# A feed-forward stage with its second products one step later, and the last norm's factor and residual taken in PSUM

## The chip, the cores and the metric

The kernel runs on one NeuronCore of a Trainium2 chip. The metric is the device time of one execution in microseconds, of which three runs are shown as a median. The engines are called PE (TensorE), DVE (VectorE), ACT (ScalarE), POOL (GpSimd) and SP (SyncE, which here only issues DMAs).

## The reference

Four graph layers follow one another on 50000 nodes of 128 features, each with a residual and a layer norm. The change touches the second half of the third layer, an attention layer, from its first inner norm to the norm behind its residual:

```python
attn = out.reshape(n, C) @ Wo + bo
residual = x
x1 = _layernorm(residual + attn, g1, b1)
ffn = jax.nn.gelu(x1 @ Wf1 + bf1, approximate=False) @ Wf2 + bf2
return _layernorm(x1 + ffn, g2, b2)
...
x = _layernorm(x + _L2_gnn_ref(x, edge_index, ...), axis=-1)
```

`Wf1` is 128 x 512 and `Wf2` 512 x 128. The kernel reads `residual + attn` as `sum_table` and `x` as `x_table`, and writes the outer norm's result as `x3`.

## The kernel before

The program is a row of stages, each between two barriers over all engines: the edge lists, their sort, the graph layers, and among them `ffn_pass` (line 1776), which is the feed-forward part above. It works on 98 blocks of 512 nodes, of which each partition holds four rows (`TB = 4`). All values are float32.

A block passes the engines like this. SP loads `a` (the sum) and `xb` (x). DVE takes the statistics of `a` (`stage_a1`: four BN_STATS, then four BN_AGGR), POOL makes the reciprocal root from the variance (`rstd_of(0, ...)`, an addition and a power on 128 x 4 values), DVE the offset -mean*rstd (`find_offset`), and ACT normalises `a` to `xn` in four pieces (`normal_x`). PE turns `xn` into columns (`turn_in`, four transpositions into `p_t`), and ACT takes them out with g1 and b1 as per-partition factor and bias (`take_x`, into `xt`). Then come, for each of four chunks of the hidden layer, a first product into one of two banks `p_h`, a gelu on ACT into `hidden` (`gelu`), and a second product that adds into `p_f` (`ffn` and `second`). DVE adds the bias bf2 and `xt` (`stage_a3`, into `yt`), PE turns `yt` back into rows (`turn_z`, into one of two banks `p_z`), and DVE takes their statistics (`stage_b1`). With POOL's root DVE then normalises `p_z` into `zn` (`normalise`, four operations, one per row of a partition), multiplies by g2 into `zg`, and adds x + b2 into `v` (`stage_b2`); x + b2 is made by POOL (`x_plus_b2`, into `xplus`). The last statistics, of `v`, the root, the offset and ACT's `normal_out` into `x3` are the outer norm, which SP stores.

What sets the order is `steps` (line 1267): each engine has a list of pairs (lag, function), and in step n it calls each function of its list, in the list's order, for block n - lag. So the list is the engine's instruction order, and semaphore waits inside the functions join the engines. The first and last steps are written out, those between run in a loop of four steps. `later(b, k)` is true where a block k earlier exists. The lags before are: SP 0, 2 and 8, DVE 0, 1, 4, 5 and 6, PE 3 and 4, ACT 2, 3, 4 and 7. On PE the whole of `ffn` for block n - 4 stands in one piece: a first product, the next first product, then in turn the second product of a chunk, which waits for that chunk's gelu of the same step, and a first product.

Of the kernel before, what the change touches and what calls it, by code (L numbers as in the profile page):

```python
# [17 lines left out]
ALU = mybir.AluOpType  # L18
ACT = mybir.ActivationFunctionType
# [4 lines left out]
P = 128  # L24
D = 128
N = 50000
E = 25000
TB = 4
BLK = TB * P
# [63 lines left out]
def later(b, lag=2):  # L93

    return not isinstance(b, int) or b >= lag
# [1680 lines left out]
def ffn_pass(nc, k, sum_table, x_table, store):  # L1776
# [3 lines left out]
    with phase(nc, "ffn") as (sb, ps, sem):  # L1780
        def two(name):
            return sb(name, [P, 2, BLK])

        a, xb = (sb(n, [P, 4, BLK]) for n in ("a", "xb"))
        xn, xt, yt, zn, zg, x3 = (two(n) for n in ("xn", "xt", "yt", "zn", "zg", "x3"))
        v = sb("v", [P, 4, BLK])
        hidden = sb("hidden", [P, 4, BLK])
        xplus = two("xplus")
        g2_block, b2_block = sb("g2_block", [P, BLK]), sb("b2_block", [P, BLK])
        stats = [sb(f"stats{i}", [P, 4, TB, 6]) for i in range(3)]  # L1790
        mv = [sb(f"mv{i}", [P, 4, TB, 2]) for i in range(3)]
        shifted, rstd = [sb(f"shifted{i}", [P, 4, TB]) for i in range(3)], [sb(f"rstd{i}", [P, 4, TB]) for i in range(3)]
        offset = [sb(f"offset{i}", [P, 4, TB]) for i in range(3)]
        p_t, p_h, p_f, p_z = ps("p_t", [P, 512]), ps("p_h", [P, 2, 512]), ps("p_f", [P, 512]), ps("p_z", [P, 2, 512])
        a_in, x_in = ([sem(f"{n}{s}") for s in range(4)] for n in ("a_in", "x_in"))
        u_stored = [sem(f"u_stored{s}") for s in range(2)]
        stats_done, aggr_done, shift_done, rstd_done = ([sem(f"{n}{i}") for i in range(3)] for n in ("stats_done", "aggr_done", "shift_done", "rstd_done"))
        offset_done = [sem(f"offset_done{i}") for i in range(3)]
        tiled, xn_done, turned, xt_ready, h_done, gelu_done, f_done, yt_done = (
            sem(n) for n in ("tiled", "xn_done", "turned", "xt_ready", "h_done", "gelu_done", "f_done", "yt_done"))  # L1800
        z_turned, zn_done, zg_done, xplus_done, v_done, x3_done = (
            sem(n) for n in ("z_turned", "zn_done", "zg_done", "xplus_done", "v_done", "x3_done"))
        block = nc.Block()
        block.__enter__()

        @block.sync
        def _(sp):
            def load(b, s, turn):  # L1810
                if later(b, 4):
                    sp.wait_ge(xn_done, b - 3)
                sp.dma_start(a[:, s, :].rearrange("p (j c) -> p j c", j=TB), block_rows(sum_table, b)).then_inc(a_in[s], 16)

            def load_x(b, s, turn):
                if later(b, 4):
                    sp.wait_ge(xplus_done, b - 3)
                sp.dma_start(xb[:, s, :].rearrange("p (j c) -> p j c", j=TB), block_rows(x_table, b)).then_inc(x_in[s], 16)

            def store_x3(b, s, turn):  # L1820
                sp.wait_ge(x3_done, b + 1)
                sp.dma_start(block_rows(store, b), x3[:, s % 2, :].rearrange("p (j c) -> p j c", j=TB)).then_inc(u_stored[s % 2], 16)

            steps(sp, [(0, load), (2, load_x), (8, store_x3)])
            for s in range(2):
                sp.wait_ge(u_stored[s], 16 * len(range(s, NODE_BLOCKS, 2)))

        @block.gpsimd
        def _(pool):
            def rstd_of(i, used):  # L1830
                def f(b, s, turn):
                    pool.wait_ge(aggr_done[i], b * TB + TB)
                    if later(b, 4):
                        pool.wait_ge(used, b - 3)
                    pool.tensor_tensor(shifted[i][:, s, :], mv[i][:, s, :, 1], k.eps[:, :], ALU.add).then_inc(shift_done[i], 1)  # L1835
                    pool.wait_ge(shift_done[i], b + 1)
                    pool.tensor_tensor(rstd[i][:, s, :], shifted[i][:, s, :], k.neg_half[:, :], ALU.pow).then_inc(rstd_done[i], 1)  # L1837
                return f

            def x_plus_b2(b, s, turn):  # L1840
                pool.wait_ge(x_in[s], turn * 16 + 16)
                if later(b):
                    pool.wait_ge(v_done, b - 1)
                pool.tensor_tensor(xplus[:, s % 2, :], xb[:, s, :], b2_block[:, :], ALU.add).then_inc(xplus_done, 1)

            pool.wait_ge(tiled, 2 * TB)
            steps(pool, [(5, rstd_of(1, zn_done)), (0, rstd_of(0, xn_done)), (4, x_plus_b2), (5, rstd_of(2, x3_done))])

        @block.vector
        def _(dve):  # L1850
# [14 lines left out]
                for j in range(TB):  # L1865
                    dve.bn_aggr(mv[i][:, s, j, :], stats[i][:, s, j, :]).then_inc(aggr_done[i], 1)  # L1866

            def normalise(i, b, s, out_, rows, done):
                dve.wait_ge(rstd_done[i], b + 1)
                for j in range(TB):  # L1870
                    ins = dve.tensor_scalar(out_[:, j * D:(j + 1) * D], rows[:, j * D:(j + 1) * D], mv[i][:, s, j, 0:1], rstd[i][:, s, j:j + 1],
                                            ALU.subtract, ALU.mult)
                ins.then_inc(done, 1)

            def find_offset(i, used):
                def find(b, s, turn):
                    dve.wait_ge(rstd_done[i], b + 1)
# [9 lines left out]
            def stage_a3(b, s, turn):  # L1887
                dve.wait_ge(f_done, b + 1)
                if later(b):
                    dve.wait_ge(z_turned, b - 1)  # L1890
                dve.scalar_tensor_tensor(yt[:, s % 2, :], p_f[:, :], k.col_of("bf2"), xt[:, s % 2, :], ALU.add, ALU.add).then_inc(yt_done, 1)

            def stage_b1(b, s, turn):
                dve.wait_ge(z_turned, b + 1)
                statistics(1, b, s, p_z[:, s % 2], zn_done)

            def stage_b2(b, s, turn):
                if later(b):
                    dve.wait_ge(zg_done, b - 1)
                normalise(1, b, s, zn[:, s % 2], p_z[:, s % 2], zn_done)  # L1900
                dve.wait_ge(zn_done, b + 1)
                if later(b):
                    dve.wait_ge(v_done, b - 1)
                dve.tensor_tensor(zg[:, s % 2, :], zn[:, s % 2, :], g2_block[:, :], ALU.mult).then_inc(zg_done, 1)
                dve.wait_ge(zg_done, b + 1)
                dve.wait_ge(xplus_done, b + 1)
                if later(b, 4):
                    dve.wait_ge(x3_done, b - 3)
                dve.tensor_tensor(v[:, s, :], zg[:, s % 2, :], xplus[:, s % 2, :], ALU.add).then_inc(v_done, 1)
                dve.wait_ge(v_done, b + 1)  # L1910
                statistics(2, b, s, v[:, s], x3_done)

            steps(dve, [(1, find_offset(0, xn_done)), (6, find_offset(2, x3_done)), (5, stage_b1), (0, stage_a1), (5, stage_b2), (4, stage_a3)])

        @block.tensor
        def _(pe):
# [5 lines left out]
                    ins = pe.transpose(p_t[:, j * P:(j + 1) * P], xn[:, s % 2, j * D:(j + 1) * D], k.ident[:, :])  # L1922
                ins.then_inc(turned, 1)

            def ffn(b, s, turn):
                pe.wait_ge(xt_ready, b + 1)
                for c in range(4):
                    if c >= 2 or later(b, 1):
                        pe.wait_ge(gelu_done, b * 4 + (c - 1))
                    pe.matmul(p_h[:, c % 2, :], k.W["Wf1"][:, c * D:(c + 1) * D], xt[:, s % 2, :], start=True, stop=True).then_inc(h_done, 1)  # L1930
                    if c >= 1:
                        second(b, c - 1)
                second(b, 3).then_inc(f_done, 1)

            def second(b, c):
                pe.wait_ge(gelu_done, b * 4 + (c + 1))
                if c == 0 and later(b, 1):
                    pe.wait_ge(yt_done, b)
                return pe.matmul(p_f[:, :], k.W["Wf2"][:, c, :], hidden[:, c, :], start=c == 0, stop=c == 3)  # L1939

            def turn_z(b, s, turn):
                pe.wait_ge(yt_done, b + 1)
                if later(b):
                    pe.wait_ge(zn_done, b - 1)
                for j in range(TB):
                    ins = pe.transpose(p_z[:, s % 2, j * D:(j + 1) * D], yt[:, s % 2, j * P:(j + 1) * P], k.ident[:, :])
                ins.then_inc(z_turned, 1)

            steps(pe, [(4, ffn), (3, turn_in), (4, turn_z)])

        @block.scalar
        def _(act):
            def take_x(b, s, turn):
                act.wait_ge(turned, b + 1)
                if later(b):
                    act.wait_ge(yt_done, b - 1)
                act.activation(xt[:, s % 2, :], p_t[:, :], ACT.Identity, scale=k.col_of("g1"), bias=k.col_of("b1")).then_inc(xt_ready, 1)  # L1957

            def gelu(c):
                def piece(b, s, turn):  # L1960
                    act.wait_ge(h_done, b * 4 + (c + 1))
                    if later(b, 1):
                        act.wait_ge(f_done, b)
                    act.activation(hidden[:, c, :], p_h[:, c % 2, :], ACT.Gelu, bias=k.col_of(f"bf1_{c}")).then_inc(gelu_done, 1)  # L1964
                return piece

            def normal_x(j):
# [24 lines left out]

            pieces = []
            for c in range(4):
                pieces += [(4, gelu(c)), (2, normal_x(c)), (7, normal_out(c))]
            steps(act, pieces + [(3, take_x)])

        block.__exit__(None, None, None)

# [111 lines left out]
```

## Time and profile before

| | us |
|---|---|
| median of three runs | 6804.9 (6799.39 to 6809.62) |
| the profiled execution | 6806.7 |
| its span in the trace | 6803.8 |
| steady part of the stage looked at | 4120 to 4900, 780.0 |
| DVE busy in it | 664.37 |
| PE busy in it (ends modelled) | 688.28 |
| ACT busy in it | 529.53 |
| POOL busy in it | 397.95 |

Times in the rows are microseconds from the span's start, and durations of single instructions in the grouped views are nanoseconds. A timeline row begins with its start and its length, then engine, line, operation and operands, and `x4` means four instructions merged into one row; brackets at its end give the engine's idle time ahead of it and who ended it. A 128x512 product in float32 is recorded as two matmuls, so two products are x4. PEld are weight loads, which overlap the products. A line number is one of the kernel before. The names of tiles carry the stage's prefix `ffn_`.

### The profile page before, as it was taken

Reading aid. Unit: us, or ns where it says so; the run is one execution under the profiler, and the core shown is the slowest. Engines: PE = TensorE matmul, PEld = TensorE weight load, DVE = VectorE, ACT = ScalarE, POOL = GpSimd, SP = SyncE. Lnnn points to the kernel's source line nnn. Section 1 sums busy time; section 2 is a strip of 40 time slices with the busy share of each in tenths; the row PEclk is TensorE's granted clock in tenths of the full one; section 3 lists DMA queues with packets and bytes.
Section 4 is the critical chain, followed back from the end, with each engine's and each line's share of the span. In section 5 each row is a group of like instructions: output and inputs, shape, how many; then the busy total and the mean of one; then the engine's idle time right before and its main releaser. Section 6 shows DMA issues by size and latency. Waiting matters only on the chain. (4 is left out here: it accounts for less than half of the span.)

```text
span 6803.8 us, 93827 instructions
## 1 busy us (share of the span) xinstructions
PE 4433.1 (65%) x17989; PEld 2613.9 (38%) x17989; DVE 4579.1 (67%) x13390; ACT 2862.1 (42%) x5929; POOL 4330.3 (64%) x4820
## 2 busy tenths in 40 slices
PE   4576663444388788855788878888866656655530
PEld 1133332333255455533455543333334444433320
DVE  6788885777644466689688868888853335556668
ACT  2244442444344334467333336666642223322237
POOL 1166665777677777733677755555557777777766
PEclk7588886777699999999899989999988778889975
DMA  3333334444377699899333322222246678889989
GB/s 116 130 99 95 92 96 131 137 137 137 102 208 209 191 283 279 251 354 373 109 85 85 85 65 81 82 81 82 83 143 207 203 241 278 280 272 321 324 289 340
DMA packets 900526, 1217.67 MB, mean 179 GB/s; under 512 B 125383, under 2 KB 532122, under 8 KB 900294
## 3 DMA queue, kind: packets, MB, share of 16 engines
q1 hardware_dynamic: 774130, 968.42, 45.1%
q0 software_dynamic: 122304, 245.49, 12.0%
q10 hardware_dynamic: 3910, 1.98, 0.1%
q14 instruction: 146, 1.20, 0.1%
q8 instruction: 36, 0.59, 0.0%
HBM read 789.45 MB, written 426.51 MB: 179 GB/s over the span
## 5 line engine op out<-in xcount | busy, mean ns | idle before, releaser
L1040 POOL DMA_INDIRECT pair<-sage_y,at_pair x588 | 581.1, 988 | 204.9 <-issue 168.4
L597 POOL DMA_INDIRECT sorted<-sort_cargo,sort_place x392 | 388.8, 992 | 218.6 <-issue 114.4
L1032 POOL DMA_INDIRECT sage_rows<-pair,at_other x392 | 394.3, 1006 | 131.7 <-issue 117.6
L1132 PE MATMUL sage_p_m<-sage_ut,all_w 128*128 128x512 f32 x588 | 370.5, 716 | 152.3 <-DVE sage_ot L1243 149.1
L1040 POOL DMA_INDIRECT pair<-conv_y,at_pair x392 | 380.1, 970 | 138.6 <-issue 113.7
L1161 ACT ACTIVATE sage_ut<-sage_p_t 128x512 f32<-128x512 f32 x294 | 175.9, 598 | 602.4 <-PE sage_p_t L1118 587.4
L1939 PE MATMUL ffn_p_f<-ffn_hidden,Wf 128*128 128x512 f32 x784 | 413.7, 619 | 0.0
L1930 PE MATMUL ffn_p_h<-ffn_xt,Wf 128*128 128x512 f32 x784 | 388.9, 598 | 2.4 <-ACT ffn_xt L1957 2.4
L530 PE MATMUL sort_look<-sort_base,sort_oh_turned 128*128 128x391 f32 x784 | 358.2, 586 | 9.6 <-DVE sort_junk L483 9.6
L1243 DVE TENSOR_SCALAR sage_ot<-sage_p_m,vec 128x512 f32<-128x512 f32 x196 | 146.1, 745 | 318.1 <-PE sage_p_m L1132 317.8
L1964 ACT ACTIVATE ffn_hidden<-ffn_p_h,vec 128x512 f32<-128x512 f32 x392 | 268.0, 684 | 214.9 <-PE ffn_p_h L1930 214.9
L1835 POOL TENSOR_TENSOR ffn_shifted<-ffn_mv,eps 128x4 f32<-128x4 f32 x294 | 58.5, 199 | 460.5 <-DVE ffn_mv L1866 460.5
L1231 DVE SCALAR_TENSOR_TENSOR conv_prod<-conv_p_m,vec,conv_gate 128x512 f32<-128x512 f32 x196 | 146.9, 750 | 256.2 <-ACT conv_gate L1167 169.5
L1118 PE MATMUL sage_p_t<-ident,sage_h 128*128 128x128 f32 x784 | 146.0, 317 | 264.2 <-DVE sage_h L1223 264.2
L1837 POOL TENSOR_TENSOR ffn_rstd<-ffn_shifted,neg_half 128x4 f32<-128x4 f32 x294 | 297.1, 1011 | 23.2 <-POOL ffn_shifted L1835 0.2
L829 PE MATMUL layer_p_s<-ident,layer_xs_rows 128*128 128x128 f32 x196 | 53.7, 428 | 390.3 <-DMA layer_xd_rows<-rows_with_vec,at_other 390.3
L547 ACT ACTIVATE sort_xn<-sort_xv,sort_offset,sort_rstd 128x128 f32<-128x128 f32 x388 | 177.5, 492 | 209.8 <-DVE sort_offset L411 209.8
L385 DVE TENSOR_SCALAR sort_oh_col<-col_iota,sort_kcol 128x391 f16<-128x391 f16 x784 | 259.8, 331 | 0.0
L503 PE MATMUL sort_total<-sort_oh_col,sort_oh_part 128*128 128x391 f16 x392 | 159.5, 504 | 152.6 <-DVE sort_oh_col L385 152.2
L1343 POOL DMA_INDIRECT sums<-layer_y,at_end x196 | 192.0, 979 | 93.4 <-issue 58.5
L483 DVE SCALAR_TENSOR_TENSOR sort_junk<-sort_look,sort_oh_col 128x391 f32<-128x391 f32 x392 | 208.2, 560 | 56.6 <-PE sort_look L530 46.2
L1118 PEld LDWEIGHTS sage_p_t<-ident,sage_h 128*128 128x128 f32 x784 | 108.1, 163 | 352.6 <-DVE sage_h L1223 228.3
(318 smaller groups left out, 14569.3 us busy)
## 6 DMA issues: line engine op xcount, KB each, us to landing
sage_a<-pair SPq DMA_DIRECT2D x196, 512.0 KB
pair<-sage_yo SPq DMA_DIRECT2D x294, 256.0 KB, 4.0
pair<-layer_zeros SPq DMA_DIRECT2D x98, 512.0 KB
pair<-conv_yo SPq DMA_DIRECT2D x196, 256.0 KB, 3.9
conv_a<-pair SPq DMA_DIRECT2D x98, 512.0 KB
value_a<-pair SPq DMA_DIRECT2D x98, 512.0 KB
last_a<-pair SPq DMA_DIRECT2D x98, 512.0 KB
sage_same<-same SPq DMA_DIRECT2D x147, 256.0 KB
```

Of the source, the lines that this page charges most:

```text
L385: dve.tensor_scalar(oh_col[w][:, s, j, :], k.col_iota[:, :], kcol[w][:, at], None, ALU.is_equal).then_inc(done, 1)
L483: dve.scalar_tensor_tensor(junk[:, w, j, :], look[w][:, j % 2, 0:NCOL], 1.0, oh_col[w][:, s, j, :], ALU.mult, ALU.mult, accum_out=found[w] ...
L530: pe.matmul(look[w][:, j % 2, 0:NCOL], oh_turned[w][:, j % 2, :], base[w][:, j % 2, :], start=True, stop=True).then_inc(looked[w], 1)
L597: pool.indirect_dma_start(out=k.sorted_dram[w][:, :], out_offset=bass.IndirectOffsetOnAxis(ap=place[w][:, s, j:j + 1], axis=0), in_=cargo[ ...
L1032: pool.indirect_dma_start(out=rows[:, b % 4, j * W:(j + 1) * W], out_offset=None, in_=source[0:NPAD, :], in_offset=bass.IndirectOffsetOnAx ...
L1040: pool.indirect_dma_start(out=halves, out_offset=bass.IndirectOffsetOnAxis(ap=k.at_pair[:, t:t + 1], axis=0), in_=y[:, b % 4, j * D:(j + 1 ...
L1118: ins = pe.transpose(p_t[:, j * P:(j + 1) * P], h[:, q % 2, cols] if paired else a[:, q % 4, cols], k.ident[:, :])
L1132: pe.matmul(p_m[0][:, :], k.W[f"fc{node[1]}1"] if gated else node[1], ut[:, q % 4, :], start=True, stop=True).then_inc(m0_done, 1)
L1837: pool.tensor_tensor(rstd[i][:, s, :], shifted[i][:, s, :], k.neg_half[:, :], ALU.pow).then_inc(rstd_done[i], 1)
L1930: pe.matmul(p_h[:, c % 2, :], k.W["Wf1"][:, c * D:(c + 1) * D], xt[:, s % 2, :], start=True, stop=True).then_inc(h_done, 1)
L1939: return pe.matmul(p_f[:, :], k.W["Wf2"][:, c, :], hidden[:, c, :], start=c == 0, stop=c == 3)
L1964: act.activation(hidden[:, c, :], p_h[:, c % 2, :], ACT.Gelu, bias=k.col_of(f"bf1_{c}")).then_inc(gelu_done, 1)
```

## The change

The second products of a block move one step later than its first ones (lag 5 beside lag 4), and stand between the first products of the next block, one by one; the input's transpositions stand in the middle of them and those of z at the end, two steps later than before (lag 6). So that two blocks can be open, `p_f` gets a second bank, `hidden` a second buffer and `xt` four in place of two. Everything behind moves two steps: DVE's `stage_a3` from lag 4 to 6 and to the head of its list, `stage_b1` and `stage_b2` from 5 to 7, the offset of the outer norm from 6 to 8, POOL's x + b2 and roots, ACT's `normal_out` from 7 to 9, and SP's load of x and its store. ACT's `take_x` moves from the end of its list to before the fourth gelu. In `stage_b2` the normalisation, the factor and the sum become two operations per row of a partition: (z - mean) * g2, in place in `p_z`, and then times rstd plus x + b2, into `v`. `zn` and `zg` are gone.

On PE, one step in the last, written-out part of the stage (where all kinds of work still run) stands so before; L1930 is a first product, L1939 a second, L1922 the input's transpositions, L1946 those of z:

```order
L1930 MATMUL ffn_p_h<-ffn_xt,Wf 128x512 x2
L1939 MATMUL ffn_p_f<-ffn_hidden,Wf 128x512
L1930 MATMUL ffn_p_h<-ffn_xt,Wf 128x512
L1939 MATMUL ffn_p_f<-ffn_hidden,Wf 128x512
L1930 MATMUL ffn_p_h<-ffn_xt,Wf 128x512
L1939 MATMUL ffn_p_f<-ffn_hidden,Wf 128x512 x2
L1922 MATMUL ffn_p_t<-ident,ffn_xn 128x128 x4
L1946 MATMUL ffn_p_z<-ident,ffn_yt 128x128 x4
```

And the same step now (L1920 first, L1928 second product, L1911 and L1938 the transpositions):

```order
L1920 MATMUL ffn_p_h<-ffn_xt,Wf 128x512
L1928 MATMUL ffn_p_f<-ffn_hidden,Wf 128x512
L1920 MATMUL ffn_p_h<-ffn_xt,Wf 128x512
L1928 MATMUL ffn_p_f<-ffn_hidden,Wf 128x512
L1911 MATMUL ffn_p_t<-ident,ffn_xn 128x128 x4
L1920 MATMUL ffn_p_h<-ffn_xt,Wf 128x512
L1928 MATMUL ffn_p_f<-ffn_hidden,Wf 128x512
L1920 MATMUL ffn_p_h<-ffn_xt,Wf 128x512
L1928 MATMUL ffn_p_f<-ffn_hidden,Wf 128x512
L1938 MATMUL ffn_p_z<-ident,ffn_yt 128x128 x4
```

First and second products now alternate all through, the second ones of the block before, and the input's transpositions have moved from behind the products into their middle.

On DVE, one step behind the loop before; `ffn_a`, `ffn_p_z` and `ffn_v` are what the three statistics read:

```order
L1880 SCALAR_TENSOR_TENSOR ffn_offset<-ffn_mv,ffn_rstd 128x4 x2
L1860 BN_STATS ffn_stats<-ffn_p_z 128x6 x4
L1866 BN_AGGR ffn_mv<-ffn_stats 128x2 x4
L1860 BN_STATS ffn_stats<-ffn_a 128x6 x4
L1866 BN_AGGR ffn_mv<-ffn_stats 128x2 x4
L1871 TENSOR_SCALAR ffn_zn<-ffn_p_z,ffn_mv,ffn_rstd 128x128 x4
L1904 TENSOR_TENSOR ffn_zg<-ffn_zn,ffn_g_block 128x512
L1909 TENSOR_TENSOR ffn_v<-ffn_zg,ffn_xplus 128x512
L1860 BN_STATS ffn_stats<-ffn_v 128x6 x4
L1866 BN_AGGR ffn_mv<-ffn_stats 128x2 x4
L1891 SCALAR_TENSOR_TENSOR ffn_yt<-ffn_p_f,vec,ffn_xt 128x512
```

And now:

```order
L1879 SCALAR_TENSOR_TENSOR ffn_yt<-ffn_p_f,vec,ffn_xt 128x512
L1855 BN_STATS ffn_stats<-ffn_p_z 128x6 x4
L1861 BN_AGGR ffn_mv<-ffn_stats 128x2 x4
L1868 SCALAR_TENSOR_TENSOR ffn_offset<-ffn_mv,ffn_rstd 128x4 x2
L1855 BN_STATS ffn_stats<-ffn_a 128x6 x4
L1861 BN_AGGR ffn_mv<-ffn_stats 128x2 x4
L1889 SCALAR_TENSOR_TENSOR ffn_p_z<-ffn_p_z,ffn_mv,ffn_g_block 128x128 x4
L1897 SCALAR_TENSOR_TENSOR ffn_v<-ffn_p_z,ffn_rstd,ffn_xplus 128x128 x4
L1855 BN_STATS ffn_stats<-ffn_v 128x6 x4
L1861 BN_AGGR ffn_mv<-ffn_stats 128x2 x4
```

The two offsets have moved behind the statistics of z, and two groups of four operations stand where a group of four and two single ones stood.

The diff, cut to its core:

```diff
-        xn, xt, yt, zn, zg, x3 = (two(n) for n in ("xn", "xt", "yt", "zn", "zg", "x3"))
-        hidden = sb("hidden", [P, 4, BLK])
+        a, xb, v, xt = (sb(n, [P, 4, BLK]) for n in ("a", "xb", "v", "xt"))
+        xn, yt, xplus, x3 = (two(n) for n in ("xn", "yt", "xplus", "x3"))
+        hidden = sb("hidden", [P, 2, 4, BLK])
...
-            steps(sp, [(0, load), (2, load_x), (8, store_x3)])
+            steps(sp, [(0, load), (4, load_x), (10, store_x3)])
...
-            steps(pool, [(5, rstd_of(1, zn_done)), (0, rstd_of(0, xn_done)), (4, x_plus_b2), (5, rstd_of(2, x3_done))])
+            steps(pool, [(7, rstd_of(1, v_done)), (0, rstd_of(0, xn_done)), (6, x_plus_b2), (7, rstd_of(2, x3_done))])
...
             def stage_b2(b, s, turn):
-                normalise(1, b, s, zn[:, s % 2], p_z[:, s % 2], zn_done)
-                dve.wait_ge(zn_done, b + 1)
-                dve.tensor_tensor(zg[:, s % 2, :], zn[:, s % 2, :], g2_block[:, :], ALU.mult).then_inc(zg_done, 1)
+                dve.wait_ge(rstd_done[1], b + 1)
+                for j in range(TB):
+                    cols = slice(j * D, (j + 1) * D)
+                    ins = dve.scalar_tensor_tensor(p_z[:, s % 2, cols], p_z[:, s % 2, cols], mv[1][:, s, j, 0:1], g2_block[:, cols], ALU.subtract, ALU.mult)
+                ins.then_inc(zg_done, 1)
                 dve.wait_ge(zg_done, b + 1)
                 dve.wait_ge(xplus_done, b + 1)
-                dve.tensor_tensor(v[:, s, :], zg[:, s % 2, :], xplus[:, s % 2, :], ALU.add).then_inc(v_done, 1)
+                for j in range(TB):
+                    cols = slice(j * D, (j + 1) * D)
+                    ins = dve.scalar_tensor_tensor(v[:, s, cols], p_z[:, s % 2, cols], rstd[1][:, s, j:j + 1], xplus[:, s % 2, cols], ALU.mult, ALU.add)
+                ins.then_inc(v_done, 1)
...
-            steps(dve, [(1, find_offset(0, xn_done)), (6, find_offset(2, x3_done)), (5, stage_b1), (0, stage_a1), (5, stage_b2), (4, stage_a3)])
+            steps(dve, [(6, stage_a3), (7, stage_b1), (1, find_offset(0, xn_done)), (8, find_offset(2, x3_done)), (0, stage_a1), (7, stage_b2)])
...
+            def second(c):
+                def piece(b, s, turn):
+                    pe.wait_ge(gelu_done, b * 4 + (c + 1))
+                    if c == 0 and later(b):
+                        pe.wait_ge(yt_done, b - 1)
+                    ins = pe.matmul(p_f[:, s % 2, :], k.W["Wf2"][:, c, :], hidden[:, s % 2, c, :], start=c == 0, stop=c == 3)
+                    if c == 3:
+                        ins.then_inc(f_done, 1)
+                return piece
...
             def turn_z(b, s, turn):
                 pe.wait_ge(yt_done, b + 1)
                 if later(b):
-                    pe.wait_ge(zn_done, b - 1)
+                    pe.wait_ge(v_done, b - 1)
...
-            steps(pe, [(4, ffn), (3, turn_in), (4, turn_z)])
+            steps(pe, [(4, first(0)), (5, second(0)), (4, first(1)), (5, second(1)), (3, turn_in), (4, first(2)), (5, second(2)), (4, first(3)), (5, second(3)),
+                       (6, turn_z)])
...
-                    if later(b, 1):
-                        act.wait_ge(f_done, b)
-                    act.activation(hidden[:, c, :], p_h[:, c % 2, :], ACT.Gelu, bias=k.col_of(f"bf1_{c}")).then_inc(gelu_done, 1)
+                    if later(b):
+                        act.wait_ge(f_done, b - 1)
+                    act.activation(hidden[:, s % 2, c, :], p_h[:, c % 2, :], ACT.Gelu, bias=k.col_of(f"bf1_{c}")).then_inc(gelu_done, 1)
...
-                pieces += [(4, gelu(c)), (2, normal_x(c)), (7, normal_out(c))]
-            steps(act, pieces + [(3, take_x)])
+                pieces += [(4, gelu(c)), (2, normal_x(c)), (9, normal_out(c))]
+                if c == 2:
+                    pieces.append((3, take_x))
+            steps(act, pieces)
```

## Rows read from the trace of the kernel before

**Rows 1.** The steady part of the stage by windows: busy time and instructions.

```profile
core 0: us, PE busy (x) PEld busy (x) DVE busy (x) ACT busy (x) POOL busy (x), PEclk, DMA share, GB/s
4120.00:4900.00 780.00, 688.28 (x1972) 303.05 (x1971) 664.37 (x2713) 529.53 (x1070) 397.95 (x576) 1.00 0.25 83
```

**Rows 2.** Timeline of DVE over one step of the loop.

```profile
4401.61 0.72 DVE L1891 SCALAR_TENSOR_TENSOR ffn_yt<-ffn_p_f,vec,ffn_xt 128x512 f32<-128x512 f32 x1
4402.25 0.15 DVE L1880 SCALAR_TENSOR_TENSOR ffn_offset<-ffn_mv,ffn_rstd 128x4 f32<-128x4 f32 x1
4403.10 0.16 DVE L1880 SCALAR_TENSOR_TENSOR ffn_offset<-ffn_mv,ffn_rstd 128x4 f32<-128x4 f32 x1 [0.70 <-POOL ffn_rstd L1837]
4403.21 0.89 DVE L1860 BATCH_NORM_STATS2 ffn_stats<-ffn_p_z 128x6 f32<-128x128 f32 x4
4404.20 0.38 DVE L1866 BATCH_NORM_AGGREGATE ffn_mv<-ffn_stats 128x2 f32<-128x6 f32 x4
4404.50 0.84 DVE L1860 BATCH_NORM_STATS2 ffn_stats<-ffn_a 128x6 f32<-128x128 f32 x4
4405.44 0.38 DVE L1866 BATCH_NORM_AGGREGATE ffn_mv<-ffn_stats 128x2 f32<-128x6 f32 x4
4406.05 1.37 DVE L1871 TENSOR_SCALAR ffn_zn<-ffn_p_z,ffn_mv,ffn_rstd 128x128 f32<-128x128 f32 x4 [0.23 <-POOL ffn_rstd L1837]
4407.45 1.53 DVE L1904 TENSOR_TENSOR ffn_zg<-ffn_zn,ffn_g_block 128x512 f32<-128x512 f32 x1
4409.02 0.69 DVE L1909 TENSOR_TENSOR ffn_v<-ffn_zg,ffn_xplus 128x512 f32<-128x512 f32 x1
4409.75 0.87 DVE L1860 BATCH_NORM_STATS2 ffn_stats<-ffn_v 128x6 f32<-128x128 f32 x4
4410.71 0.38 DVE L1866 BATCH_NORM_AGGREGATE ffn_mv<-ffn_stats 128x2 f32<-128x6 f32 x4
4411.01 0.72 DVE L1891 SCALAR_TENSOR_TENSOR ffn_yt<-ffn_p_f,vec,ffn_xt 128x512 f32<-128x512 f32 x1
```

**Rows 3.** Timeline of POOL in the same step, its sum of x and b2.

```profile
4407.17 1.27 POOL L1844 TENSOR_TENSOR ffn_xplus<-ffn_xb,ffn_b_block 128x512 f32<-128x512 f32 x1
```

**Rows 4.** Timeline in the drain, without input statistics: the same three operations.

```profile
4965.89 1.27 POOL L1844 TENSOR_TENSOR ffn_xplus<-ffn_xb,ffn_b_block 128x512 f32<-128x512 f32 x1
4966.03 1.37 DVE L1871 TENSOR_SCALAR ffn_zn<-ffn_p_z,ffn_mv,ffn_rstd 128x128 f32<-128x128 f32 x4 [1.47 <-POOL ffn_rstd L1837]
...
4967.43 0.69 DVE L1904 TENSOR_TENSOR ffn_zg<-ffn_zn,ffn_g_block 128x512 f32<-128x512 f32 x1
```

**Rows 5.** Timeline of PE over one step of the drain.

```profile
4971.64 1.95 PE L1930 MATMUL ffn_p_h<-ffn_xt,Wf 128*128 128x512 f32 x4
...
4976.19 1.02 PE L1930 MATMUL ffn_p_h<-ffn_xt,Wf 128*128 128x512 f32 x2
4977.05 2.07 PE L1939 MATMUL ffn_p_f<-ffn_hidden,Wf 128*128 128x512 f32 x4
4978.95 0.60 PE L1922 MATMUL ffn_p_t<-ident,ffn_xn 128*128 128x128 f32 x4
4979.96 0.66 PE L1946 MATMUL ffn_p_z<-ident,ffn_yt 128*128 128x128 f32 x4 [0.41 <-DVE ffn_yt L1891]
4980.45 1.95 PE L1930 MATMUL ffn_p_h<-ffn_xt,Wf 128*128 128x512 f32 x4
```

**Rows 6.** Waits in 4120 to 4900: total us, times, longest.

```profile
PE ffn_p_z L1946 <- DVE ffn_yt L1891: 91.7, 82, 1.3
```

**Rows 7.** Timeline: first products of blocks 0 and 97, last aggregation.

```profile
4068.76 1.22 PE L1930 MATMUL ffn_p_h<-ffn_xt,Wf 128*128 128x512 f32 x1 [2.38 <-ACT ffn_xt L1957]
...
4989.27 0.66 PE L1930 MATMUL ffn_p_h<-ffn_xt,Wf 128*128 128x512 f32 x1
...
5004.93 0.38 DVE L1866 BATCH_NORM_AGGREGATE ffn_mv<-ffn_stats 128x2 f32<-128x6 f32 x4
```

**Rows 8.** DVE groups by line over the span: busy us, mean ns.

```profile
L466 DVE SCALAR_TENSOR_TENSOR sort_junk<-sort_key_row,sort_key_now,before 128x128 f32<-128x128 int32 x392 | 110.7, 344 | 0.0
...
L1197 DVE SCALAR_TENSOR_TENSOR conv_p_x<-conv_p_x,conv_scale 128x512 f32<-128x512 f32 x49 | 34.0, 694 | 3.0 <-PE conv_p_x L1098 2.9
```

More of the change, by code:

```diff
@@ L1782, in two @@
             return sb(name, [P, 2, BLK])
-        a, xb = (sb(n, [P, 4, BLK]) for n in ("a", "xb"))
-        xn, xt, yt, zn, zg, x3 = (two(n) for n in ("xn", "xt", "yt", "zn", "zg", "x3"))
-        v = sb("v", [P, 4, BLK])
-        hidden = sb("hidden", [P, 4, BLK])
-        xplus = two("xplus")
+        a, xb, v, xt = (sb(n, [P, 4, BLK]) for n in ("a", "xb", "v", "xt"))
+        xn, yt, xplus, x3 = (two(n) for n in ("xn", "yt", "xplus", "x3"))
+        hidden = sb("hidden", [P, 2, 4, BLK])
         g2_block, b2_block = sb("g2_block", [P, BLK]), sb("b2_block", [P, BLK])
@@ L1793, in ffn_pass @@
         offset = [sb(f"offset{i}", [P, 4, TB]) for i in range(3)]
-        p_t, p_h, p_f, p_z = ps("p_t", [P, 512]), ps("p_h", [P, 2, 512]), ps("p_f", [P, 512]), ps("p_z", [P, 2, 512])
+        p_t, p_h, p_f, p_z = ps("p_t", [P, 512]), ps("p_h", [P, 2, 512]), ps("p_f", [P, 2, 512]), ps("p_z", [P, 2, 512])
         a_in, x_in = ([sem(f"{n}{s}") for s in range(4)] for n in ("a_in", "x_in"))
@@ L1800, in ffn_pass @@
             sem(n) for n in ("tiled", "xn_done", "turned", "xt_ready", "h_done", "gelu_done", "f_done", "yt_done"))
-        z_turned, zn_done, zg_done, xplus_done, v_done, x3_done = (
-            sem(n) for n in ("z_turned", "zn_done", "zg_done", "xplus_done", "v_done", "x3_done"))
+        z_turned, zg_done, xplus_done, v_done, x3_done = (sem(n) for n in ("z_turned", "zg_done", "xplus_done", "v_done", "x3_done"))
         block = nc.Block()
@@ L1866, in statistics @@
                     dve.bn_aggr(mv[i][:, s, j, :], stats[i][:, s, j, :]).then_inc(aggr_done[i], 1)
[L1868 to L1873, printed above, removed]
             def find_offset(i, used):
@@ L1890, in stage_a3 @@
                     dve.wait_ge(z_turned, b - 1)
-                dve.scalar_tensor_tensor(yt[:, s % 2, :], p_f[:, :], k.col_of("bf2"), xt[:, s % 2, :], ALU.add, ALU.add).then_inc(yt_done, 1)
+                dve.scalar_tensor_tensor(yt[:, s % 2, :], p_f[:, s % 2, :], k.col_of("bf2"), xt[:, s, :], ALU.add, ALU.add).then_inc(yt_done, 1)
             def stage_b1(b, s, turn):
                 dve.wait_ge(z_turned, b + 1)
-                statistics(1, b, s, p_z[:, s % 2], zn_done)
+                statistics(1, b, s, p_z[:, s % 2], v_done)
             def stage_b2(b, s, turn):
-                if later(b):
-                    dve.wait_ge(zg_done, b - 1)
-                normalise(1, b, s, zn[:, s % 2], p_z[:, s % 2], zn_done)
-                dve.wait_ge(zn_done, b + 1)
-                if later(b):
-                    dve.wait_ge(v_done, b - 1)
-                dve.tensor_tensor(zg[:, s % 2, :], zn[:, s % 2, :], g2_block[:, :], ALU.mult).then_inc(zg_done, 1)
+                dve.wait_ge(rstd_done[1], b + 1)
[3 more added lines that the diff above has]
+                ins.then_inc(zg_done, 1)
                 dve.wait_ge(zg_done, b + 1)
@@ L1923, in turn_in, with first, piece @@
                 ins.then_inc(turned, 1)
-            def ffn(b, s, turn):
-                pe.wait_ge(xt_ready, b + 1)
-                for c in range(4):
+            def first(c):
+                def piece(b, s, turn):
+                    if c == 0:
+                        pe.wait_ge(xt_ready, b + 1)
                     if c >= 2 or later(b, 1):
                         pe.wait_ge(gelu_done, b * 4 + (c - 1))
[L1930 to L1939, printed above, removed]
+                    pe.matmul(p_h[:, c % 2, :], k.W["Wf1"][:, c * D:(c + 1) * D], xt[:, s, :], start=True, stop=True).then_inc(h_done, 1)
+                return piece
+            def second(c):
+                def piece(b, s, turn):
+                    pe.wait_ge(gelu_done, b * 4 + (c + 1))
[4 more added lines that the diff above has]
+                        ins.then_inc(f_done, 1)
+                return piece
             def turn_z(b, s, turn):
@@ L1954, in take_x @@
                 act.wait_ge(turned, b + 1)
-                if later(b):
-                    act.wait_ge(yt_done, b - 1)
-                act.activation(xt[:, s % 2, :], p_t[:, :], ACT.Identity, scale=k.col_of("g1"), bias=k.col_of("b1")).then_inc(xt_ready, 1)
+                if later(b, 4):
+                    act.wait_ge(yt_done, b - 3)
+                act.activation(xt[:, s, :], p_t[:, :], ACT.Identity, scale=k.col_of("g1"), bias=k.col_of("b1")).then_inc(xt_ready, 1)
             def gelu(c):
```

## The prediction

> **What bounds the kernel now.** The change touches one stage only, the feed-forward stage, so I went from the stage to its steady state, then to the busiest engine in it, and only then to the waits. The window on the steady part [rows 1] shows VectorE (DVE) busy 664.4 of 780 us, TensorE (PE) 688.3 by its modelled ends, ScalarE 529.5 and GpSimd (POOL) 398.0; the granted TensorE clock is 1.00, the upper level, 2.4 GHz. Block 0's first product starts at 4068.76 and block 97's at 4989.27 [rows 7]: 97 periods in 920.5 us, 9.49 us a block. To see who sets that period I laid out one step of DVE [rows 2], from start to start. From one yt (4401.61) to the next (4411.01) it takes 9.40 us, and DVE stands still only twice, 0.70 us before the second offset and about 0.31 us before the normalisation (its row says 0.23), both times for a reciprocal root from GpSimd. PE in turn waits 91.7 us in 82 blocks, 1.1 us each, for DVE's yt [rows 6]. So DVE sets the period, 8.39 us of work and 1.01 us of waits.
>
> The trace has a second piece of evidence. In the last blocks DVE has no input statistics to make, and there a step of PE takes 8.81 us (4971.64 to 4980.45) [rows 5], with a wait for yt of 0.41 us left in it. That is what the old order of PE costs once DVE is lighter. A kernel that relieved DVE alone would come to about 8.8 us; the reordering of PE has to give the rest.
>
> **DVE part by part.** Removed in each block: four normalisations, the product with g2 and the sum: start to start 1.40 + 1.57 + 0.73 = 3.70 us [rows 2]. Of the 1.57 us, 0.84 is not arithmetic: the product lasts 1.53 us while GpSimd forms x+b2 at 4407.17 [rows 3], and ends just 0.54 us after that sum; in the drain, where the sum at 4965.89 lies beside the normalisation instead, the same product takes 0.69 us, and the normalisation, which reads PSUM, takes its usual 1.37 us [rows 4].
> Added: two groups of four operations on 128 columns, (z - mean)*g2 in place in PSUM and then z*rstd + (x+b2). The old trace has no such operation on 128 columns out of PSUM. The nearest row is the normalisation itself, also 128 columns from PSUM with per-partition scalars: four in 1.37 us, 1.40 to the next. From below, statistics over 128 columns of PSUM run four in 0.89 us [rows 2]; from above, an in-place operation of this kind on 512 columns of PSUM lasts 694 ns, and it can hardly be that 128 columns cost as much [rows 8]. A scalar-tensor-tensor operation on 128 columns in SBUF lasts 344 ns [rows 8], which also gives 1.4 us for four one behind another. I take 1.40 us a group, 2.80 us in all (bounds 1.84 and 5.55).
> The new operations are eight where there were six. The Trainium skill ("VectorE: DVE Perf Modes", section "Rules for kernel authors") speaks against this: it advises not to fuse for speed and to keep the number of operations low, since each pays its drain. By its table in the section on the TRN2 errata, an operation of 128 columns out of PSUM is 120+128 cycles, an estimate of 0.26 us; eight are 2.1 us, DVE would have 6.8 us a step, and the sum would not change, since PE is longer, but the third rival below would lose its chance.
>
> The waits. The order on DVE is now yt, statistics of z, both offsets, statistics of the input, the two groups, statistics of v. The root for z comes 1.85 us after its aggregation starts (4404.20 to 4406.05); ahead of the first group now stand 0.30 + 0.15 + 0.11 + 0.94 + 0.30 = 1.80 us of other work, so 0.05 us is left. The root for v comes some 1.8 us after its aggregation; until its offset there are now yt and the statistics of z, 2.4 us, so the wait of 0.70 us goes. DVE's step: 9.40 - 3.70 - 1.01 = 4.69 us of untouched work, + 2.80 + 0.05 = 7.54 us.
>
> **PE part by part.** Its step holds the same eight products and eight transpositions. Products one behind another start 0.86 us apart (4976.19 to 4977.05), the input's transpositions take 1.01 - 0.41 = 0.60 us and those of z 0.49 us [rows 5]; a join ahead of transpositions costs up to 0.18 us (two products and the join from 4977.05 to 4978.95 are 1.90 us). Now each second product belongs to a block whose gelu was finished a step ago, and between two first products on the same bank stand one second product, the next first one and another second one: 2.6 us, in which gelu (0.69 us) fits three times. The waits that remain all point a step back: z's transpositions wait for yt, made early in the same DVE step, and for v of two blocks earlier; behind them on PE is the next step's first product, for which gelu waits, so a late v would stop PE and ScalarE both, but v has almost a whole step of slack. Second products wait for yt of two blocks earlier (two banks), gelu for second products of two blocks earlier. The new input column is finished in the middle of ScalarE's step, between third and fourth gelu, ahead of the product that needs it. PE's step: 8 x 0.857 + 0.60 + 0.49 + 0.10 = 8.05 us. ScalarE needs 529.5/82 = 6.5 us and GpSimd 4.9 us a block, both under it.
> SP's loads of x and its stores move two steps with their users, in the same order in the queue, each with its distance of two steps kept; the DMA engines are busy a quarter of the time [rows 1], so I cost this at nothing.
>
> So PE becomes the bound at 8.05 us and DVE fits under it with 0.5 us to spare.
>
> **Sum.** 97 x (9.49 - 8.05) = 139.7 us. Against it stands the drain. Before, from block 97's first product to its last aggregation is 4989.27 to 5004.93, 15.7 us [rows 7]. Now these lie three steps apart: DVE steps without input statistics, in which the wait for the root takes that place (0.64 + 0.99 + 1.85 + 1.40 + 1.40 + 0.96 + 0.30 = 7.54 us), three of them and a last one without yt (6.9 us), 29.5 us: 13.7 us more. In the fill the first step has no second products, I take 2 us for it. The net is -128 us. The profiled execution itself took 6806.7 us, so 6678.7; the median of the runs shown is 1.8 us lower, 6677 us.
>
> **Rivals.**
> First: DVE stays the bound. If GpSimd's sum of x+b2, which now falls beside the two groups, holds them up as it held up the product with g2, DVE's step is 7.54 + 0.84 = 8.38 us; the gain is 97 x 1.11 - 13.7 = 94 us, 6711 us. Against it: the normalisation from PSUM beside the same sum was not held up [rows 4], and the new operations have one operand in PSUM too. The Trainium skill ("SBUF — State Buffer", section "Who interferes with whom") says the same of operations with at most one SBUF input; by that rule this rival falls, and here the trace agrees, with 1.37 us beside the sum. For it: no row shows that for a scalar-tensor-tensor operation on 128 columns.
> Second: the reordering does not do what it says, and PE keeps its waits for gelu and for yt, as in the drain: 8.81 us, 97 x 0.68 - 13.7 = 52 us, 6753 us. For it: the whole gain over 8.81 us rests on PE running without a gap, which no stretch of the trace shows over a whole step. Against it: four products in a row already do so.
> Third, slower: in-place operations on PSUM cost by the instruction and not by the column, 0.69 us each as on 512 columns. Then DVE needs 4.69 + 8 x 0.69 + 0.05 = 10.3 us, 97 x 0.8 = 78 us more, and the drain, four such steps, 25 us more: about 6905 us. It decides from about 0.58 us an operation on. Against it: 344 ns for 128 columns beside 694 ns for 512 [rows 8].
>
> **How the numbers follow.** My forecast 0.76, with a range of its own of 6657 (no joins, PE at 7.85 us) to 6697 (8.25 us); first rival 0.12; second 0.07; third 0.03; no difference 0.02. A measurement of this kernel tells about 0.2%, 14 us, from no change. Faster are the forecast and two rivals, 0.95; same 0.02; slower 0.03. The range takes in the first rival with some room, 6655 to 6725; outside stay 0.12 or so.
>
> **What would show it.** Right: first products of neighbouring blocks start about 8.05 us apart, PE has no wait for DVE left and no gelu wait ahead of second products, the groups last about 1.4 us each whether or not GpSimd's sum is beside them, and DVE waits up to 0.5 us a step, before yt, for PE's last second product. If PE waits for yt or v, DVE is the bound and the first rival holds; if ahead of second products it waits for gelu, the second. The forecast is wrong if the groups take over 1.65 us each, for then DVE passes PE.

## The result: 6649 us, the gain 28 us larger than forecast

The changed kernel takes 6648.9 us (median of four runs, 6642.6 to 6654.5) where the kernel before took 6807.3 beside it: 0.9766 of it, 95% interval 0.9754 to 0.9779, 158 us less. The forecast was 6677 us, and the range ended at 6655. Direction and mechanism came as forecast; one term of the sum, the price of the transpositions on PE, was too large.

The stage by windows, the same columns as [rows 1]:

```profile
core 0: us, PE busy (x) PEld busy (x) DVE busy (x) ACT busy (x) POOL busy (x), PEclk, DMA share, GB/s
4120.00:4800.00 680.00, 680.00 (x2110) 335.50 (x2109) 595.65 (x3072) 558.93 (x1142) 428.97 (x615) 1.00 0.30 101
```

PE is busy for all of the 680 us, at the same granted clock of 1.00 as before; DVE has 84 us to spare. First products of blocks 0 and 97 and the last aggregation, the rows that answer to [rows 7]:

```profile
4071.97 3.78 PE L1920 MATMUL ffn_p_h<-ffn_xt,Wf 128*128 128x512 f32 x4 [1.99 <-ACT ffn_xt L1950]
...
4822.49 1.02 PE L1920 MATMUL ffn_p_h<-ffn_xt,Wf 128*128 128x512 f32 x2
...
4849.59 0.38 DVE L1861 BATCH_NORM_AGGREGATE ffn_mv<-ffn_stats 128x2 f32<-128x6 f32 x4
```

97 periods take 750.5 us, 7.74 us each where they were 9.49: 170.0 us less. The end behind block 97's first product is 27.1 us long, 11.4 more than before. Together that is -158.6 us in the stage, as much as the median moved. The two profiled executions themselves differ by only 151.1 us in span (6803.8 to 6652.7): outside the stage the second was 7.5 us longer, 3.2 ahead of it and 4.3 behind, in code that the change does not touch.

One step of PE (timeline, from one transposition of z to the next; L1920 is a first product, L1928 a second, L1911 the input's transpositions, L1938 those of z), which answers to [rows 5]:

```profile
4403.83 0.60 PE L1938 MATMUL ffn_p_z<-ident,ffn_yt 128*128 128x128 f32 x4
4404.27 1.02 PE L1920 MATMUL ffn_p_h<-ffn_xt,Wf 128*128 128x512 f32 x2
4405.13 1.02 PE L1928 MATMUL ffn_p_f<-ffn_hidden,Wf 128*128 128x512 f32 x2
4405.98 1.02 PE L1920 MATMUL ffn_p_h<-ffn_xt,Wf 128*128 128x512 f32 x2
4406.84 1.02 PE L1928 MATMUL ffn_p_f<-ffn_hidden,Wf 128*128 128x512 f32 x2
4407.70 0.60 PE L1911 MATMUL ffn_p_t<-ident,ffn_xn 128*128 128x128 f32 x4
4408.14 1.02 PE L1920 MATMUL ffn_p_h<-ffn_xt,Wf 128*128 128x512 f32 x2
4409.00 1.02 PE L1928 MATMUL ffn_p_f<-ffn_hidden,Wf 128*128 128x512 f32 x2
4409.86 1.02 PE L1920 MATMUL ffn_p_h<-ffn_xt,Wf 128*128 128x512 f32 x2
4410.72 1.02 PE L1928 MATMUL ffn_p_f<-ffn_hidden,Wf 128*128 128x512 f32 x2
4411.57 0.60 PE L1938 MATMUL ffn_p_z<-ident,ffn_yt 128*128 128x128 f32 x4
```

No row has a wait in brackets. Read the starts, not the lengths: a group of four transpositions is a row of 0.60 us, but the product behind it starts 0.44 us after the group's start (4407.70 to 4408.14; 4403.83 to 4404.27). Each pair of rows overlaps. The step is eight products of 0.86 us and two groups of 0.44 us, 7.74 us.

The same step on DVE, which answers to [rows 2], and POOL's sum in it, which answers to [rows 3]:

```profile
4404.03 0.75 DVE L1879 SCALAR_TENSOR_TENSOR ffn_yt<-ffn_p_f,vec,ffn_xt 128x512 f32<-128x512 f32 x1 [0.56 <-PE ffn_p_f L1928]
4404.70 0.88 DVE L1855 BATCH_NORM_STATS2 ffn_stats<-ffn_p_z 128x6 f32<-128x128 f32 x4
4405.68 0.38 DVE L1861 BATCH_NORM_AGGREGATE ffn_mv<-ffn_stats 128x2 f32<-128x6 f32 x4
4405.98 0.24 DVE L1868 SCALAR_TENSOR_TENSOR ffn_offset<-ffn_mv,ffn_rstd 128x4 f32<-128x4 f32 x2
4406.19 0.88 DVE L1855 BATCH_NORM_STATS2 ffn_stats<-ffn_a 128x6 f32<-128x128 f32 x4
4407.17 0.38 DVE L1861 BATCH_NORM_AGGREGATE ffn_mv<-ffn_stats 128x2 f32<-128x6 f32 x4
4407.47 1.13 DVE L1889 SCALAR_TENSOR_TENSOR ffn_p_z<-ffn_p_z,ffn_mv,ffn_g_block 128x128 f32<-128x128 f32 x4
4408.63 1.13 DVE L1897 SCALAR_TENSOR_TENSOR ffn_v<-ffn_p_z,ffn_rstd,ffn_xplus 128x128 f32<-128x128 f32 x4
4409.79 0.87 DVE L1855 BATCH_NORM_STATS2 ffn_stats<-ffn_v 128x6 f32<-128x128 f32 x4
4410.76 0.38 DVE L1861 BATCH_NORM_AGGREGATE ffn_mv<-ffn_stats 128x2 f32<-128x6 f32 x4
4411.86 0.75 DVE L1879 SCALAR_TENSOR_TENSOR ffn_yt<-ffn_p_f,vec,ffn_xt 128x512 f32<-128x512 f32 x1 [0.73 <-PE ffn_p_f L1928]
```

```profile
4408.88 1.28 POOL L1839 TENSOR_TENSOR ffn_xplus<-ffn_xb,ffn_b_block 128x512 f32<-128x512 f32 x1
```

Both new groups take 1.16 us from start to start, the second with POOL's sum beside it, the first without: it holds nothing up. Both waits for a root are gone. What is left is DVE's wait before yt for PE's last second product, in the list of waits of 4120 to 4780 (us in total, times, longest):

```profile
DVE ffn_yt L1879 <- PE ffn_p_f L1928: 48.8, 85, 0.7
```

That list has no wait of PE for DVE at all, in place of [rows 6].

### The profile page after: what moved, and what is told of

Same layout as the page of the kernel before. It is cut to its first block and busy times, and to the rows that moved or that the text cites. A ratio compares the mean times of both kernels' runs of the same rounds, so it can differ in the third digit from the quotient of the medians.

```text
span 6652.7 us, 93973 instructions
## 1 busy us (share of the span) xinstructions
PE 4373.8 (66%) x17989; PEld 2627.6 (39%) x17989; DVE 4452.9 (67%) x13586; ACT 2854.5 (43%) x5929; POOL 4350.1 (65%) x4820
## 5 line engine op out<-in xcount | busy, mean ns | idle before, releaser
L1920 PE MATMUL ffn_p_h<-ffn_xt,Wf 128*128 128x512 f32 x784 | 402.6, 596 | 3.0 <-ACT ffn_xt L1950 3.0
L1928 PE MATMUL ffn_p_f<-ffn_hidden,Wf 128*128 128x512 f32 x784 | 399.8, 592 | 0.0
```

The lines of the kernel that those rows point to most:

```text
L1928: ins = pe.matmul(p_f[:, s % 2, :], k.W["Wf2"][:, c, :], hidden[:, s % 2, c, :], start=c == 0, stop=c == 3)
```

## The experiments

Theory throughout: before, DVE set 9.49 us; the new order takes PE's waits away, the work taken off DVE lets PE become the bound, and neither half can give the whole. The main rivals were that one half does it all, and that the operations in PSUM matter as such. Block periods below are first product of block 0 to that of block 97, over 97, from each run's own timeline. Every kernel was timed in four runs. The diffs are shortened: argument lists are abridged, and buffers, copies and semaphore waits that go with them are left out. The drain is the stage's end behind the last block's first product.

**The new order alone.** The changed kernel, with its `stage_b2` put back:

```diff
-  scalar_tensor_tensor(p_z, p_z, mean, g2, subtract, mult)       x4
-  scalar_tensor_tensor(v, p_z, rstd, xplus, mult, add)           x4
+  tensor_scalar(zn, p_z, mean, rstd, subtract, mult)             x4
+  tensor_tensor(zg, zn, g2, mult)
+  tensor_tensor(v, zg, xplus, add)
```

> The changed order on all engines, but normalisation, factor g2 and sum as three kinds of operation as before. Theory (the period is the longer of PE's own 7.75 us and DVE's own work): DVE does 7.09 - 2.32 + 3.70 = 8.47 us a block, so the period is about 8.47 us and the time 97 x 0.72 = 70 us plus some 3 us of drain over the changed kernel: 6722 us. Rival (the order alone brought the gain, DVE's work is hidden): 6649 us.

Measured 6756.7 us (ratio 0.9912, 0.9896 to 0.9929), above both numbers; the period is 8.62 us. DVE and POOL in one step:

```profile
4407.85 1.37 DVE L1889 TENSOR_SCALAR ffn_zn<-ffn_p_z,ffn_mv,ffn_rstd 128x128 f32<-128x128 f32 x4
4409.26 1.75 DVE L1900 TENSOR_TENSOR ffn_zg<-ffn_zn,ffn_g_block 128x512 f32<-128x512 f32 x1
4411.03 0.69 DVE L1905 TENSOR_TENSOR ffn_v<-ffn_zg,ffn_xplus 128x512 f32<-128x512 f32 x1
```

```profile
4409.18 1.27 POOL L1840 TENSOR_TENSOR ffn_xplus<-ffn_xb,ffn_b_block 128x512 f32<-128x512 f32 x1
```

DVE has no wait in this step (in 4120 to 4780 it waits for PE 18 times, 5.9 us in all), and PE waits for its yt again, 0.76 us here. The order moves POOL's sum so that it starts 0.08 us ahead of the product with g2, which now lasts 1.75 us, and ends 0.56 us after the sum. Before it was 1.53 [rows 2]: the price of the hold-up is no constant, it depends on how far into the sum the product begins.

**The operations in PSUM alone.** The kernel before, its order untouched, with the two groups of four in `stage_b2` (the diff above, turned round).

> The old order, with the two operations a tile in PSUM. Theory (the old order of PE costs 8.81 us a block once DVE is lighter): 97 x 0.68 = 66 us under the kernel before, 6741 us. Rival (DVE's saving is the whole gain, PE's order would have followed): DVE 4.69 + 2.32 + 1.01 = 8.02 us a block, 143 us under before, 6664 us.

Measured 6762.7 us (0.9924, 0.9907 to 0.9941), period 8.91. One PE step:

```profile
4404.87 0.65 PE L1947 MATMUL ffn_p_z<-ident,ffn_yt 128*128 128x128 f32 x4 [0.48 <-DVE ffn_yt L1891]
...
4413.68 0.66 PE L1947 MATMUL ffn_p_z<-ident,ffn_yt 128*128 128x128 f32 x4 [0.41 <-DVE ffn_yt L1891]
```

The old order costs PE 8.81 us in this step though DVE is lighter, the step that the drain of the old trace had already shown [rows 5]. DVE now waits 0.85 us there for PE's second product; the step in [rows 2] has no such wait. Of the 1.07 us over the new order's 7.74, 0.57 stand ahead of the transpositions of z, which wait for the yt of the products just made. So the halves alone give 59 and 53 us, together 158: each alone runs into the other engine. The new order changes the lists of all engines at once; which of its parts takes away which wait no run separates.

**POOL's sum moved, nothing else.** The kernel before, one line of POOL's list:

```diff
-steps(pool, [(5, rstd_of(1)), (0, rstd_of(0)), (4, x_plus_b2), (5, rstd_of(2))])
+steps(pool, [(5, rstd_of(1)), (4, x_plus_b2), (0, rstd_of(0)), (5, rstd_of(2))])
```

> The kernel before, only with x + b2 moved ahead of the input's root in POOL's list, so that it no longer lies beside the product with g2. Theory (POOL's sum holds that product up for 0.84 us): the product takes 0.69 us, DVE needs 8.56 us a block, the old order of PE 8.81 us, so 66 us under before, 6741 us. Rival (the product is slow by itself, or the wait just moves): 6807 us.

Measured 6754.6 us (0.9914, 0.9897 to 0.993), period 8.91, as with the operations in PSUM alone. The product with g2, DVE in one step:

```profile
4406.50 0.71 DVE L1904 TENSOR_TENSOR ffn_zg<-ffn_zn,ffn_g_block 128x512 f32<-128x512 f32 x1
```

It lasts 0.71 us in place of 1.53, with no instruction of DVE changed: the hold-up by POOL is shown. And one moved line gives the old order all that the new operations give it.

**The new order with the sum moved.** The first kernel of this kind had, against its text below, the same code as the order alone. It says only how well that one repeats: 6749.6 us, 0.9908 (0.9891 to 0.9924).

> The new order on TensorE with the old normalisation, product with g2 and sum (as in the run with the order alone), but with GpSimd's sum x+b2 moved ahead of the input's reciprocal root, so that it lies beside the normalisation out of PSUM and no longer beside the product with g2. Theory: in the run with the order alone VectorE sets the period, 8.71 us, and 1.06 us of that is the product's hold-up by the sum (1.75 us against 0.69); without it VectorE needs 7.65 us, less than TensorE's 7.74, and the kernel takes 6650 to 6665 us: the two operations in PSUM are then worth nothing beyond the hold-up that they avoid. Rival A: the two operations save VectorE time by themselves, and the order with the old six operations stays bound by VectorE at 8.4 us or more, 6720 us or more. Rival B: the hold-up only moves (the sum of the second operand beside the next operation from SBUF, or the later input root delays the input's column), and the time stays at 6757.

The second has the line moved:

```diff
-steps(pool, [(7, rstd_of(1)), (0, rstd_of(0)), (6, x_plus_b2), (7, rstd_of(2))])
+steps(pool, [(7, rstd_of(1)), (6, x_plus_b2), (0, rstd_of(0)), (7, rstd_of(2))])
```

> The run before this one had the same code as the run with the order alone, so it tells only how well a time repeats. Here GpSimd's sum x+b2 does move ahead of the input's reciprocal root, on top of the new order with the old normalisation, product with g2 and sum. Theory: with the order alone VectorE sets the period, 8.71 us, of which 1.06 us is the product's hold-up by the sum (1.75 us against 0.69); without it VectorE needs 7.65 us, less than TensorE's 7.74, and the kernel takes 6645 to 6665 us. The operations in PSUM are then worth nothing beyond the hold-up that they avoid. Rival A: the two operations save VectorE time by themselves, and the old six stay the bound at 8.4 us or more, 6720 us or more. Rival B: the hold-up only moves, to another operation of VectorE beside the sum, or the later root of the input delays the input's column, and the time stays at 6750 to 6757.

Measured 6655.0 us (0.9781, 0.9765 to 0.9797), period 7.74. DVE and POOL, one step:

```profile
4407.91 1.37 DVE L1889 TENSOR_SCALAR ffn_zn<-ffn_p_z,ffn_mv,ffn_rstd 128x128 f32<-128x128 f32 x4
4409.32 0.70 DVE L1900 TENSOR_TENSOR ffn_zg<-ffn_zn,ffn_g_block 128x512 f32<-128x512 f32 x1
4410.05 0.69 DVE L1905 TENSOR_TENSOR ffn_v<-ffn_zg,ffn_xplus 128x512 f32<-128x512 f32 x1
```

```profile
4407.77 1.27 POOL L1840 TENSOR_TENSOR ffn_xplus<-ffn_xb,ffn_b_block 128x512 f32<-128x512 f32 x1
```

The sum now lies beside the normalisation out of PSUM, the product takes 0.70 us, and PE runs without a gap. The interval overlaps that of the change. So on this stage, with the new order, the operations in PSUM are worth about what moving one line is worth; the 0.55 us that they save beyond it (1.41 + 0.73 + 0.73 = 2.87 us start to start against 2.32) lies under PE and shows only in the drain, 27.1 us against 29.3.

**Transpositions of z made twice.** `for j in range(TB)` around them becomes `for j in list(range(TB)) * 2`; the second four write the same values.

> The changed kernel with the four transpositions of z made twice in each block. Theory (four transpositions cost PE 4 x 0.11 = 0.44 us of issue and no join): 97 x 0.44 = 43 us more, 6692 us. The prediction's price (0.49 to 0.60 us with a join): 53 us more, 6702 us. Rival (PE is not the bound): 6649 us.

Measured 6690.5 us (0.982, 0.9803 to 0.9836), 42 us above the change; period 8.16, 0.43 more. PE:

```profile
4407.41 1.04 PE L1938 MATMUL ffn_p_z<-ident,ffn_yt 128*128 128x128 f32 x8
4408.29 1.02 PE L1920 MATMUL ffn_p_h<-ffn_xt,Wf 128*128 128x512 f32 x2
```

Eight transpositions hold the next product off for 0.88 us, so four cost 0.44, the distance of the starts; neither 0.49 nor 0.60. It also shows that PE is the bound: what is added to it arrives in the time.

**One and two operations more on DVE.** Ahead of yt the same operation once or twice more, into a tile that nobody reads:

```diff
+for i in range(1):   # 2 in the second kernel
+    dve.scalar_tensor_tensor(spare[i][:, s % 2, :], p_f[:, s % 2, :], bf2, xt[:, s, :], add, add)
```

> The changed kernel with one more operation on DVE in each block, a copy of the yt operation (128x512) into a spare tile. Theory (PE sets 7.75 us, DVE has 7.09 us of its own): DVE comes to 7.76 us, just PE's, so 0 to 6 us more, 6649 to 6655 us, and DVE's wait ahead of yt is gone. Rival (DVE sets the period, its wait for PE is only handed round): 97 x 0.67 = 65 us more, 6714 us.

> The changed kernel with two more such operations on DVE in each block. Theory: DVE 7.09 + 1.34 = 8.43 us a block, 97 x 0.68 = 66 us more and a few of drain, about 6718 us. Rival (DVE sets the period already): 130 us more, 6779 us. Rival (there is more slack than the trace shows): 6649 us.

One more: 6663.7 us (0.9786, 0.977 to 0.9802), period 7.76, and DVE no longer waits for PE. The median is 15 us over the change, more than the forecast of 0 to 6, but little of it lies in the steady part: the profiled runs differ by 9.5 us, 2.3 in the 97 periods and 7.3 in the drain. Two more: 6725.8 us (0.9881, 0.9864 to 0.9897), period 8.38, 0.62 more for the second operation, and PE waits for yt:

```profile
4403.46 0.65 PE L1941 MATMUL ffn_p_z<-ident,ffn_yt 128*128 128x128 f32 x4 [0.73 <-DVE ffn_yt L1882]
```

So DVE had about one such operation of slack, 0.65 us.

**Second products in float16.** `hidden` and Wf2 are held in float16, so that a second product is one matmul in place of two; these two operands are rounded to float16.

```diff
-hidden = sb("hidden", [P, 2, 4, BLK])
+hidden, wf2_16 = sb("hidden", [P, 2, 4, BLK], F16), sb("wf2_16", [P, 4, D], F16)
-pe.matmul(p_f, Wf2[:, c, :], hidden[:, s % 2, c, :], ...)
+pe.matmul(p_f, wf2_16[:, c, :], hidden[:, s % 2, c, :], ...)
```

> The changed kernel with hidden and Wf2 in float16, so the second products run in one pass: less precise than the other kernels. Theory (PE sets the period): PE falls to 4 x 0.86 + 4 x 0.21 + 0.88 = 5.2 us a block, DVE with 7.1 us becomes the bound, 97 x 0.65 = 63 us less, about 6587 us. Rival (DVE or a wait between the engines sets the period): 6649 us.

Measured 6582.7 us (0.9673, 0.9657 to 0.9689), the fastest of all, period 7.05. A second product now holds the next instruction off for 0.21 us in place of 0.86, and PE waits for DVE instead:

```profile
4404.64 0.66 PE L1939 MATMUL ffn_p_z<-ident,ffn_yt 128*128 128x128 f32 x4 [1.91 <-DVE ffn_yt L1880]
```

DVE's own step of the change, 7.10 us (4404.03 to 4411.86 from yt to yt, less the 0.73 us of waiting), is the new bound: in this run yt follows yt after 7.11 us without a wait (4403.76 to 4410.87). That PE was the bound of the change is shown from this side too.

## Why the mechanism came as predicted, and which step of the sum failed

- **What bounds, before and after**: right. DVE's 8.39 us of work and 1.01 us of waits, the hold-up of 0.84 us in it (shown by the moved sum), and the old order's 8.81 us behind it (shown by the operations in PSUM alone, 8.91 on the average of the 97 periods) are as read; PE is the bound afterwards.
- **PE's step, "8 x 0.857 + 0.60 + 0.49 + 0.10 = 8.05 us"**: this step failed, in the size of its transpositions and of the join ahead of them. The products are right; the transpositions were priced at 1.19 us with the join and cost 0.88, two groups at 0.44. That is 0.31 us a block, 97 x 0.31 = 30 us, the whole miss in the stage (158.6 against the forecast 128); two smaller errors, in drain and fill, cancel. 0.60 was read off as a row's length with the following wait taken off (1.01 - 0.41, [rows 5]); that length reaches 0.16 us into the next product's row. 0.49 was a distance of starts, but behind a wait of PE: the group above with two operations more on DVE, which had waited too, is followed after 0.49 us (4403.46 to 4403.95), the groups that had not after 0.44. The old trace held the right number: inside the group that starts at 4978.95 [rows 5] the second transposition starts at 4979.06 and the third at 4979.17, 0.11 us apart, four in 0.44.

```profile
4979.06 0.49 PE L1922 MATMUL ffn_p_t<-ident,ffn_xn 128*128 128x128 f32 x3
...
4979.17 0.38 PE L1922 MATMUL ffn_p_t<-ident,ffn_xn 128*128 128x128 f32 x2
```

- **The join**: the 0.18 us that the two last second products took over 1.72 [rows 5] are no price of transpositions. The last product starts 0.05 us after its chunk's gelu ends (4977.25 + 0.69), as it does in every block from 15 to 84: a wait for the gelu of the same step that is too short for brackets; with the new order it is gone, and transpositions start 0.86 us after the product ahead of them. The low end of 6657, named "no joins", left 0.99 us for the transpositions, so it stayed too high.

```profile
4977.25 0.69 ACT L1964 ACTIVATE ffn_hidden<-ffn_p_h,vec 128x512 f32<-128x512 f32 x1 [0.27 <-PE ffn_p_h L1930]
...
4977.99 0.70 PE L1939 MATMUL ffn_p_f<-ffn_hidden,Wf 128*128 128x512 f32 x1
```

- **DVE's new groups, 1.40 us each**: too high for the same kind of reason, 1.16 measured. One operation is a row of about 0.35 us, as the 344 ns of [rows 8] suggested, but four end after 1.13, so they start 0.26 us apart. The Trainium skill's table ("VectorE: DVE Perf Modes", TRN2 errata), which gave an estimate of 0.26 us in the prediction, agrees with that distance. It changed nothing in the time: DVE's slack is 0.5 to 0.7 us a step instead of the forecast 0.5.
- **The waits for roots go**: right, both. The first group starts 0.30 us after the aggregation ahead of it (4407.17 to 4407.47), as soon as any operation behind an aggregation does; the 0.05 us kept for it were not needed.
- **The drain, 13.7 us more**: 11.4; the lighter groups (2 x 0.24 us, four times) account for 1.9 of the difference. The 2 us for the fill stand in the sum as a gain (139.7 - 13.7 + 2.0 = 128). Hardly any of it shows: the 97 periods from block 0's first product take 750.5 us, and 97 steps of 7.74 are 750.8. Ahead of that product nothing changed, 10.8 us from the stage's first DMA to it after and 10.9 before.
- **SP's moved loads and stores at nothing**: no wait of PE, DVE or ACT for them appears in the steady part.
- **First rival, the hold-up falls on the new groups**: fell. The second group has the sum beside it in 91 of 98 blocks and the first group in 6, each time for over 0.5 us, and no group of either kind takes over 1.14 us. The same sum lengthens the product of two operands in SBUF to 1.75 us. The rule in the Trainium skill ("SBUF — State Buffer", section "Who interferes with whom") agrees in both.
- **Second rival, PE keeps its waits**: fell, no wait is left. **Third, a price by the instruction in PSUM**: fell, 0.26 us apart where it needed 0.58.

What the prediction did not see is that DVE's part had a cheaper way. It split the 3.70 us that leave DVE into 0.84 of hold-up and 2.86 of work, but put only their replacement into the sum, and did not ask what DVE's step would be without the hold-up alone: 9.40 - 1.01 - 0.84 = 7.55 us, already under PE. The kernel with the order and the moved line has it at 7.59 (from one normalisation, 4400.32, to the next, 4407.91).

## What to carry to other kernels

Price an instruction on a pipelined engine by the distance from its start to the next start where nothing waits, never by the length of its row, and take that distance from a stretch without waits. When two engines have nearly the same step, ask of each half of a change what the other engine's step is; a half alone may show only a third of the gain. Before arithmetic is rewritten to make a long elementwise operation shorter, see what a neighbour engine does beside it: here moving one line of another engine's list did as much.

## What the runs showed of the hardware

A product of two operands in SBUF on DVE lasts 0.70 us alone, 1.53 us when it begins 0.28 us into POOL's sum of 1.27 us, and 1.75 us when it begins 0.08 us into it: in all 161 blocks of the two kernels in which it begins inside the sum it ends 0.54 to 0.56 us after it, so most of it runs only once the sum is over. Operations with an operand in PSUM beside the same sum keep their length (1.37 us for four normalisations, 1.13 for the new four).
